# A two-layer graph and mixture-of-experts kernel: type planes and edge offsets made ahead, logits lagging by a step, block rows asked for a block ahead

## Chip, core and metric

One core of one Trainium2 chip runs the whole program in one launch. The metric is the device time of that launch in microseconds. Every float product is fp32; the small type planes are bf16.

## What is computed

6250 nodes with 256 features, 200000 edges sorted by target node, each with a source, a type (0 to 7) and a weight. Four layers, each added to its input:

```python
edge_index = jnp.stack([src, dst])
x = x + _L0_gnn_ref(_layernorm(x, axis=-1), src, dst, edge_weight, L0_gnn_weight)
x = x + _L0_ffn_ref(_layernorm(x, axis=-1)[None], ...)[0]
x = x + _L1_gnn_ref(_layernorm(x, axis=-1), L1_gnn_W, L1_gnn_W_root, L1_gnn_bias, edge_index, edge_type_8)
x = x + _L1_ffn_ref(_layernorm(x, axis=-1)[None], ...)[0]
```

- `_L0_gnn_ref`: rows `x[src] * weight` are summed by `dst`, then one 256x256 product.
- `_L0_ffn_ref`: all tokens share one routing (logits of the mean token) to two of eight experts of 256x512x256 with gelu, then a layer norm.
- `_L1_gnn_ref`: for each type r, the mean of `x[src]` over the edges of that type into the node, times `W[r]`, summed over r, plus `x @ W_root + bias`, relu.
- `_L1_ffn_ref`: every token picks its own two of eight experts by softmax(`x @ gate_w + gate_b`), and gets `sum of gate * (gelu(x @ w1 + b1) @ w2 + b2)`.

## The kernel before, in words

Nodes lie in 50 tiles of 128; two tiles make a step, so there are 25 steps. Edges are padded to 392 groups of 512 (four columns of 128), and 8 groups make a turn: 49 turns. The engines run the same loops side by side and meet at semaphores.

**Start.** SP loads x, the edge lists and weights. DVE normalizes x into `acc`; SP stores it as `table0` in five chunks (L509) and behind that fills two scratch buffers `xbuf` in DRAM with zero rows (L512, 16.5 MB). DVE casts the targets (`dst_f`, L971) and types, works out which turns belong to which step, and then counts `seg[0]["added"]` up by 8, on which POOL's first gather waits.

**Layer-0 gathers (260 to 2200 us and their start).** `pool_gather` (L251): for each group POOL waits until a slot of the ring of 8 is free (`added`) and ScalarE has copied the group's row numbers (`idx_slot`, L267), and issues four indirect gathers of 128 rows. ScalarE scales the rows by the edge weight. DVE (`dve_turn`) writes eight type columns beside the rows (`types`, L298), computes `rel_node`, the target less the tile's first node (L280), and a one-hot matrix S of it, 128x512 (L284). PE (`product`, L353) multiplies S by the rows into `bank[k % 2]`, DVE adds the result to `acc` (L309) and counts `added`. A group whose edges span two tiles goes through S, product and add a second time (`If hi > lo`). At a step's end the 256x256 product and statistics follow.

**Middle (2260 to 3060 us).** The shared experts, then `table1`: each node's row times each of the eight `W_rel`, stored for layer 1, and the root product into `acc`.

**Layer-1 gathers (3064 to 5193 us).** The same ring on `table1`, without scaling. Here the one-hot is weighted by the inverse count of the edge's (node, type): SP broadcasts the group's types to 24 partitions (`typ_rows`, L558, a ring of 2); DVE compares them with the partition's number modulo 8 (`lane8`) to a bf16 plane TT (L303); PE multiplies TT by `invT` for the tile (`inverse_counts`, L347) into bank 2 or 3; DVE makes S from that in four operations of 128x128 (L290). On DVE the order within a group is TT of the next group, `rel_node`, S, and the add of the group before.

At a step's end (`step`, `norm`, `read_logits`, `make_gates`) DVE adds relu and residual, takes statistics (L1230 to L1239), writes the normalized rows `q` (L1245); PE transposes q (L744), ScalarE copies it (L689), PE computes the logits (L858), DVE reads them (L1189), and makes two gates per token (to L1221). After 12 steps and after all, `place_set` works out where each token of the first and of the second set of tiles goes in `xbuf`, by expert.

**Expert blocks (5258 to 5794 us).** POOL scatters the rows to `xbuf` after its last gather. 63 blocks of 256 rows with one expert each follow. For block j SP asks for rows (L585), W1 (L573), bias (L577), W2 (L579), and stores block j-3 (L589); PE transposes block j+1 (L744), computes the hidden products of j (L895) and the output of j-1 (L908); DVE adds the bias (L1324). Three slots for rows and weights. Then POOL gathers each token's two rows back and DVE combines them.

## Time and profile before

| | us |
|---|---|
| median of 3 runs (5863.65 to 5867.95) | 5866.64 |
| the profiled execution's own time | 5867.87 |
| its span | 5866.0 |
| PE, POOL, DVE, ACT busy in it | 3772.8, 3289.9, 2266.4, 1440.8 |

How to read it: the profile's page gives busy time over the whole span, but the stages have different limits, so the rows below are taken by stage. A timeline row is start, length, engine, line, operation, what it writes and reads, and in brackets how long the engine sat idle before it and what ended that. SPq rows are DMAs as SP issues them. PE operations are merged where they follow closely (x8 is eight).

### The profile page before, as it was taken

What the parts mean: (1) busy time and instruction counts of PE and PEld (TensorE: products, weight loads), DVE (VectorE), ACT (ScalarE), POOL (GpSimd) and SP (SyncE); (2) the same over time, 40 slices, a digit from 0 to 9 for tenths busy, and PEclk for the clock granted to TensorE, in tenths of its full rate; (3) what the DMA queues carried; (4) which work ended last, traced back from release to release, by engine and by line L of the source; (5) the groups of instructions that cost most, each with busy time, mean ns of one, the idle gap of its engine ahead of it and who ended that gap; (6) DMA issues with size and microseconds to landing.
All of it is one profiled execution on the core that took longest, in us unless ns stands there. A gap on an engine that the chain in (4) does not pass through costs nothing.

```text
span 5866.0 us, 68218 instructions
## 1 busy us (share of the span) xinstructions
PE 3772.8 (64%) x14536; PEld 2716.2 (46%) x14537; DVE 2266.4 (39%) x6797; ACT 1440.8 (25%) x3474; POOL 3289.9 (56%) x3403
## 2 busy tenths in 40 slices
PE   0365666556556567999985556656565656549984
PEld 0244444444444444666654444444344434437773
DVE  4133333333333333222224555554554555530112
ACT  0244444443444432222220111010000010012221
POOL 3377777777777770000017777776666767671123
PEclk9688777878887878999997878777777877879997
DMA  6233333333333331111123333333333333346675
GB/s 232 78 102 103 103 102 102 101 102 101 101 102 102 102 101 63 60 69 66 63 83 113 110 111 113 113 107 99 100 98 97 105 101 111 105 142 228 223 230 180
DMA packets 322686, 663.04 MB, mean 113 GB/s; under 512 B 69643, under 2 KB 162317, under 8 KB 322262
## 3 DMA queue, kind: packets, MB, share of 16 engines
q0 software_dynamic: 160720, 440.09, 25.8%
q1 hardware_dynamic: 161794, 221.32, 11.2%
q14 instruction: 146, 1.20, 0.1%
q8 instruction: 26, 0.43, 0.0%
HBM read 566.24 MB, written 111.41 MB: 116 GB/s over the span
## 4 chain that ended last, share of the span: by engine, by line
PE 33%; POOL 19%; issue 14%; DVE 13%; DVEq 9%; DMA 6%; another core or an unknown queue 2%; ACT 2%; SPq 1%; POOLq 0%; ACTq 0%
POOL G L251 17%; PE bank L353 13%; PE bank L825 6%; DVE S L290 5%; DMA G<-xbuf 3%; PE bank L809 3%; PE bank L798 3%; DVEq L279 2%; PE bank L895 2%; PE bank L908 2%; DMA G<-table,idx_slot 2%; DVE rel_node L280 1%; PE bank L744 1%; DVEq L235 1%
## 5 line engine op out<-in xcount | busy, mean ns | idle before, releaser
L251 POOL DMA_INDIRECT G<-table,idx_slot x3136 | 3052.4, 973 | 1254.8 <-issue 950.4
L353 PE MATMUL bank<-G,S 128*128 128x264 f32 (+1 forms) x7040 | 2187.0, 467 | 1220.6 <-ACT G L270 552.5
L353 PEld LDWEIGHTS bank<-G,S 128*128 128x128 f32 x7040 | 1553.4, 231 | 1744.1 <-issue 1289.5
L309 DVE TENSOR_TENSOR acc<-acc,bank 128x264 f32 (+1 forms) x880 | 374.5, 426 | 1374.0 <-PE bank L353 1282.6
L270 ACT ACTIVATE G<-G,w_e 128x256 f32<-128x256 f32 x1568 | 666.6, 496 | 0.0
L290 DVE SCALAR_TENSOR_TENSOR S<-iota,rel_node,bank 128x128 f32<-128x128 f32 x1760 | 494.0, 343 | 196.8 <-PE bank L347 135.1
L449 POOL TENSOR_TENSOR ln_rs<-ln_ve,minus_half 128x2 f32<-128x2 f32 x50 | 34.8, 697 | 804.9 <-DVE ln_ve L1138 804.9
L347 PE MATMUL bank<-invT,TT 24*128 x1760 | 192.5, 240 | 433.8 <-DVE TT L303 433.8
L267 ACT COPY idx_slot<-idx 128x4 int32 x392 | 69.3, 193 | 1401.2 <-DMA G<-table,idx_slot 1381.9
L347 PEld LDWEIGHTS bank<-invT,TT 24*128 24x128 bf16 x1760 | 112.1, 102 | 592.2 <-issue 590.7
L825 PE MATMUL bank<-Wrel,hnT 128*128 128x512 f32 x800 | 351.6, 592 | 0.7 <-ACT hnT L663 0.7
L284 DVE TENSOR_TENSOR S<-iota,rel_node 128x512 f32<-128x512 f32 x440 | 305.5, 694 | 38.6 <-issue 9.5
L267 ACT COPY idx_slot<-src_i 128x4 int32 x392 | 74.5, 190 | 927.2 <-DMA G<-table,idx_slot 926.6
L280 DVE TENSOR_SCALAR rel_node<-dst_f,tile_base 128x4 f32 x880 | 215.4, 245 | 179.2 <-issue 179.2
L303 DVE TENSOR_SCALAR TT<-typ_rows,lane 24x512 bf16<-24x512 int32 x392 | 189.8, 493 | 218.8 <-issue 212.7
L476 POOL DMA_INDIRECT wx<-ybuf,wx x48 | 45.4, 946 | 338.7 <-DMA ybuf<-S 217.5
L895 PE MATMUL bank<-G 128*128 128x256 f32 x1008 | 233.5, 386 | 0.0
L825 PEld LDWEIGHTS bank<-Wrel,hnT 128*128 128x128 f32 x800 | 151.9, 190 | 170.9 <-issue 167.4
L1324 DVE TENSOR_TENSOR S<-bank,G 128x512 f32<-128x512 f32 x63 | 43.6, 692 | 484.1 <-PE bank L908 484.1
L908 PE MATMUL bank<-wx,qh 128*128 128x256 f32 x1008 | 227.7, 379 | 0.0
L669 ACT COPY Y<-bank 128x512 f32<-128x512 f32 x200 | 117.3, 586 | 425.1 <-PE bank L825 425.1
L908 PEld LDWEIGHTS bank<-wx,qh 128*128 128x128 f32 x1008 | 191.5, 190 | 26.0
(202 smaller groups left out, 2774.9 us busy)
## 6 DMA issues: line engine op xcount, KB each, us to landing
table<-Y SPq DMA_DIRECT2D x200, 256.0 KB, 2.0
G<-table,idx_slot POOLq DMA_INDIRECT x3136, 2.7
wx<-in_W SPq DMA_DIRECT2D x65, 512.0 KB, 5.8
G<-in_W SPq DMA_DIRECT2D x63, 512.0 KB, 6.7
typ_rows<-in_typ_flat SPq DMA_DIRECT2D x392, 48.0 KB
G<-xbuf SPq DMA_DIRECT2D x63, 256.0 KB, 6.3
ybuf<-S SPq DMA_DIRECT2D x63, 256.0 KB, 6.0
G<-in_b SPq DMA_DIRECT2D x63, 128.0 KB, 4.8
```

The lines of the kernel that those rows point to most:

```text
L251: pool.indirect_dma_start(G[:, k, j, 0:D], None, table[:, :], bass.IndirectOffsetOnAxis(ap=idx_slot[:, k, j:j + 1], axis=0),).then_inc(gat ...
L270: last = nc.scalar.activation(G0[:, k, j, 0:D], G0[:, k, j, 0:D], ACT.Copy, scale=w_e[:, bass.ds(g * 4 + j, 1)])
L280: nc.vector.tensor_scalar(rel_node[:, :], dst_f[:, bass.ds(g * 4, 4)], tile_base[:, bass.ds(t, 1)], None, ALU.subtract)
L284: return nc.vector.tensor_tensor(S[:, slot, :, :], iota[:, :].unsqueeze(1).to_broadcast([P, 4, P]), rel_node[:, :].unsqueeze(2).to_broadca ...
L290: last = nc.vector.scalar_tensor_tensor(out=S[:, slot, j, :], in0=iota[:, :], scalar=rel_node[:, j:j + 1], in1=ps[:, j * P:(j + 1) * P], o ...
L303: return nc.vector.tensor_scalar(TT[:, k % 2, :, :].rearrange("p j e -> p (j e)"), typ_rows[:, k % TYPE_RING, :], lane8[0:3 * R, :], None, ...
L309: return nc.vector.tensor_tensor(rows, rows, ps[:, 0:width], ALU.add)
L347: last = pe.matmul(ps[:, j * P:(j + 1) * P], TT[:, slot, j, :], invT[:, bass.ds(t * P, P)], start=True, stop=True)
L353: last = pe.matmul(ps[:, 0:width], S[:, slot, j, :], G[:, k, j, 0:width], start=(j == 0), stop=(j == 3))
L825: mm = pe.matmul(bank[4 + r % 2][:, :], hnT[:, k, t * P:(t + 1) * P], Wrel[:, k, r * 2 * D:(r + 1) * 2 * D], start=(k == 0), stop=(k == KD ...
L895: mm = pe.matmul(bank[2 + 2 * (j % 2) + u][:, v * TOK:(v + 1) * TOK], W1s[:, j % XR, k, f * P:(f + 1) * P], xT[:, j % 2, k, :], start=(k = ...
L908: mm = pe.matmul(bank[6 + j % 2][:, t * D:(t + 1) * D], qh[:, j % 2, f, t * P:(t + 1) * P], W2s[:, j % XR, f, :], start=(f == 0), stop=(f ...
```

## The change

Three things.

1. **Made ahead of the gathers.** `dst_rel` takes the place of `dst_f`: the target less the first node of the group's lowest tile, for all groups at once, from a broadcast load of `range_dram`. Only the second pass of a group that spans two tiles still computes `rel_node`. And DVE compares all types with r for r = 0 to 7, into two buffers `hot`; SP stores each as a row of `hot_dram`, ahead of the fills of `xbuf` on its queue. In layer 1 SP loads from it, for two groups at a time, three copies of eight rows into TT (a ring of 4 pairs). `typ_rows`, `lane8` and DVE's TT operation are gone.
2. **Lag.** In step b PE, ScalarE and DVE do the transposition, logits and gates of step b-1; step 0 stands ahead of the loop, and a `flush` behind the last. The first `place_set` comes after 13 steps and not 12.
3. **Rows a block ahead.** SP asks for the rows of block j+1 before the weights of block j.

```diff
 def dve_turn(dve, layer, i):
-            def one_hot(g, t, slot, inverse_counts, ps):
-                dve.drain()
-                nc.vector.tensor_scalar(rel_node[:, :], dst_f[:, bass.ds(g * 4, 4)], tile_base[:, bass.ds(t, 1)],
-                                        None, ALU.subtract)
+            def one_hot(g, rel, slot, inverse_counts, ps):
                 dve.drain()
...
                     last = nc.vector.scalar_tensor_tensor(
-                        out=S[:, slot, j, :], in0=iota[:, :], scalar=rel_node[:, j:j + 1],
+                        out=S[:, slot, j, :], in0=iota[:, :], scalar=rel(j, 1),
                         in1=ps[:, j * P:(j + 1) * P], op0=ALU.is_equal, op1=ALU.mult)
...
-                dve.wait_ge(rows_in[k % TYPE_RING], i * (16 * (ring // TYPE_RING)) + 16 * (k // TYPE_RING + 1))
-                return nc.vector.tensor_scalar(TT[:, k % 2, :, :].rearrange("p j e -> p (j e)"),
-                                               typ_rows[:, k % TYPE_RING, :], lane8[0:3 * R, :], None,
-                                               ALU.is_equal).then_inc(sg["TT"], 1)
...
-                    one_hot(g, lo, k % 2, lambda: dve.wait_ge(sg["W"], i * ring + (k + 1)),
+                    one_hot(g, lambda j, n: dst_rel[:, bass.ds(g * 4 + j, n)], k % 2, lambda: dve.wait_ge(sg["W"], i * ring + (k + 1)),
                             bank[2 + k % 2]).then_inc(sg["S"], 1)
 def pe_turn(pe, layer, i):
-                    pe.wait_ge(sg["TT"], i * ring + (k + 2 + TYPE_RING))
-                    inverse_counts(bank[2 + (k + 1) % 2], ranges[k + 1][0], (k + 1) % 2).then_inc(sg["W"], 1)
+                    pe.wait_ge(types_in[(k + 1) // 2], i * 48 + 48)
+                    inverse_counts(bank[2 + (k + 1) % 2], ranges[k + 1][0], k + 1).then_inc(sg["W"], 1)
 SP
+            for r in range(R):
+                sp.wait_ge(s["hot_ready"], r + 1)
+                sp.dma_start(hot_dram[r].rearrange("(p c) -> p c", p=P), hot[:, r % 2, :]).then_inc(hot_out[r % 2], 16)
...
-                    sp.wait_ge(seg[1]["TT"], g + 1)
-                    sp.dma_start(typ_rows[:, k % TYPE_RING, :], typ_flat.rearrange("(a g) -> a g", a=1)
-                                 [:, bass.ds(g * GE, GE)].to_broadcast([3 * R, GE])).then_inc(rows_in[k % TYPE_RING], 16)
+            with sp.Fori(0, TURNS) as i:
+                for h in range(TYPE_RING):
+
+                    sp.wait_ge(seg[1]["added"], i * RINGS[1] + (2 * h + 2))
+                    for part in range(3):
+                        sp.dma_start(TT[part * R:(part + 1) * R, h, :, :].rearrange("p j e -> p (j e)"),
+                                     hot_dram[:, bass.ds(i * RINGS[1] * GE + h * 2 * GE, 2 * GE)]).then_inc(types_in[h], 16)
...
-            sp.wait_ge(s["place_ready"], 1)
+            sp.wait_ge(sent[0], 32 * len(SETS[0]))
+            sp.wait_ge(s["place_ready"], 2)
+            load_rows(0)
             for j in range(NBLK):
...
-                load_rows(j)
+                if j + 1 == SET_FIRST[1]:
+                    sp.wait_ge(sent[1], 32 * len(SETS[1]))
+                if j + 1 < NBLK:
+                    load_rows(j + 1)
                 load_weights(j)
 DVE, start
+            v.tensor_scalar(lo_base, all_lo[:, :, 0], float(P), None, ALU.mult)
+            dve.drain()
+            v.tensor_tensor(dst_rel[:, :].rearrange("p (g j) -> p g j", j=4), dst_rel[:, :].rearrange("p (g j) -> p g j", j=4),
+                            lo_base.unsqueeze(2).to_broadcast([P, NG, 4]), ALU.subtract)
...
+            for r in range(R):
+                if r >= 2:
+                    dve.wait_ge(hot_out[r % 2], 16 * (r // 2))
+                v.tensor_scalar(hot[:, r % 2, :], types_flat, float(r), None, ALU.is_equal).then_inc(s["hot_ready"], 1)
 
             dve.drain().then_inc(seg[0]["added"], RINGS[0])
 DVE, layer 1
-            def step(b):
+            def step(b, lagged=True):
                 turns_of_step(dve, b, lambda i: dve_turn(dve, 1, i))
-                norm(b)
-                read_logits(b)
-                make_gates(b)
+                residual(b)
+                if lagged:
+                    read_logits(b - 1)
+                norm(b, q_used=lagged)
+                if lagged:
+                    make_gates(b - 1)
 PE, layer 1
-            def step(b):
+            def step(b, lagged=True):
                 turns_of_step(pe, b, lambda i: pe_turn(pe, 1, i))
-                transpose_q(b)
-                logit_products(b)
+                if lagged:
+                    transpose_q(b - 1)
+                    logit_products(b - 1)
```

How the order on the engines changes, at three places. DVE, one group of layer 1, before (TT is the type plane, `rel_node` the offset, S the weighted one-hot, ISA a register instruction):

```order
L303 TENSOR_SCALAR TT<-typ_rows,lane 24x512
L280 ISA
L280 TENSOR_SCALAR rel_node<-dst_f,tile_base 128x4
L320 REGISTER_ALU
L290 SCALAR_TENSOR_TENSOR S<-iota,rel_node,bank 128x128 x4
L309 ISA
L309 TENSOR_TENSOR acc<-acc,bank 128x256
```

The same place now:

```order
L292 ISA
L292 SCALAR_TENSOR_TENSOR S<-iota,dst_rel,bank 128x128
L292 ISA
L292 SCALAR_TENSOR_TENSOR S<-iota,dst_rel,bank 128x128
L305 ISA
L305 TENSOR_TENSOR acc<-acc,bank 128x256
```

TT and `rel_node` have gone, and the four S operations (two are shown) have a register instruction each ahead of them. DVE at the end of a layer-1 step, before (`sd`, `rs` and `q` belong to the normalized rows, `logits` and `gcol` to the gates):

```order
L1239 TENSOR_SCALAR sd<-mv 128x2
L1241 RECIPROCAL rs<-sd 128x2
L1245 TENSOR_SCALAR q<-acc,mv,rs 128x256 x2
L1189 TENSOR_TENSOR logits<-bank,gbb 128x16
L1192 TENSOR_REDUCE gcol<-logits 128x2
L1194 TENSOR_TENSOR gs<-logits,gcol 128x16
L1201 TENSOR_REDUCE gcol<-gs 128x2
```

The same place now:

```order
L1269 TENSOR_SCALAR sd<-mv 128x2
L1219 TENSOR_TENSOR logits<-bank,gbb 128x16
L1222 TENSOR_REDUCE gcol<-logits 128x2
L1224 TENSOR_TENSOR gs<-logits,gcol 128x16
L1273 RECIPROCAL rs<-sd 128x2
L1280 TENSOR_SCALAR q<-acc,mv,rs 128x256 x2
L1231 TENSOR_REDUCE gcol<-gs 128x2
```

The logits, now those of the step before, are read ahead of this step's `q`. SP at the start of the expert blocks, before (G from xbuf is a block's rows, the others its weights and bias):

```order
L585 DMA G<-xbuf 128x2x256
L415 TENSOR_LOAD wx
L416 ISA
L573 DMA G<-in_W_1 128x2x512
L577 ISA
L577 DMA G<-in_b_1 128x256
L579 DMA wx<-in_W_1 128x4x256
L585 DMA G<-xbuf 128x2x256
```

The same place now:

```order
L596 DMA G<-xbuf 128x2x256 x2
L419 TENSOR_LOAD wx
L420 ISA
L584 DMA G<-in_W_1 128x2x512
L588 ISA
L588 DMA G<-in_b_1 128x256
L590 DMA wx<-in_W_1 128x4x256
L596 DMA G<-xbuf 128x2x256
```

Two blocks' rows stand ahead of the first weights, and from there on each row load is for one block later than before.

## Rows read from the trace of the kernel before

**Rows 1.** Windows: stretch, length, busy PE, PEld, DVE, ACT, POOL; PEclk, DMA share, GB/s.
```profile
100.00:240.00 140.00, 18.87 (x40) 12.57 (x40) 7.34 (x20) 10.40 (x26) 20.96 (x21) 0.68 0.19 71
260.00:2200.00 1940.00, 1171.24 (x3707) 833.09 (x3706) 720.85 (x1921) 814.99 (x2022) 1479.85 (x1506) 0.79 0.35 102
3064.00:5193.00 2129.00, 1285.59 (x5543) 912.42 (x5544) 1112.76 (x3750) 195.27 (x554) 1511.77 (x1569) 0.77 0.37 106
5292.00:5776.00 484.00, 438.88 (x2083) 372.56 (x2082) 60.46 (x105) 130.78 (x290) 66.51 (x70) 0.99 0.71 231
```
**Rows 2.** POOL's gathers, layer 0 then 1: busy, mean; idle; then min/median/max ns.
```profile
L251 POOL DMA_INDIRECT G<-table,idx_slot x1506 | 1479.8, 983 | 458.8 <-issue 446.6 <-DVE acc L309 11.9 <-ACT idx_slot L267 0.3
...
L251 POOL DMA_INDIRECT G<-table,idx_slot x1568 | 1511.6, 964 | 642.8 <-issue 472.3 <-DVE acc L309 162.6 <-ACT idx_slot L267 7.9
...
L251 POOL DMA_INDIRECT G<-table,idx_slot x1568: 940/946/1333, 3064.7 to 5191.4; - x196
```
**Rows 3.** Timeline of the start, DVE, SP's queue and POOL.
```profile
50.10 0.98 DVE L971 CAST dst_f<-wx 128x1568 f32<-128x1568 int32 x1
50.44 3.10 SPq L512 DMA_DIRECT2D xbuf<-in_x  x2
...
60.58 1.18 POOL L251 DMA_INDIRECT G<-table,idx_slot  x1 [14.96 <-issue]
...
246.97 1.13 POOL L251 DMA_INDIRECT G<-table,idx_slot  x1 [15.50 <-ACT idx_slot L267]
```
**Rows 4.** DMA issues of the page: count, KB each, median us to landing.
```profile
table<-Y SPq DMA_DIRECT2D x200, 256.0 KB, 2.0
```
**Rows 5.** Timeline of DVE over a step's end in layer 1.
```profile
4309.48 0.47 DVE L303 TENSOR_SCALAR TT<-typ_rows,lane 24x512 bf16<-24x512 int32 x1
4310.16 0.23 DVE L280 TENSOR_SCALAR rel_node<-dst_f,tile_base 128x4 f32 x1 [0.22 <-issue]
...
4319.13 0.42 DVE L309 TENSOR_TENSOR acc<-acc,bank 128x256 f32 x1 [1.79 <-PE bank L353]
...
4326.58 0.17 DVE L1189 TENSOR_TENSOR logits<-bank,gbb 128x16 f32<-128x16 f32 x1 [3.33 <-PE bank L858]
...
4339.32 1.05 DVE L303 TENSOR_SCALAR TT<-typ_rows,lane 24x512 bf16<-24x512 int32 x2 [6.69 <-issue]
...
4341.04 1.12 DVE L290 SCALAR_TENSOR_TENSOR S<-iota,rel_node,bank 128x128 f32<-128x128 f32 x4 [0.17 <-issue]
...
4354.80 0.42 DVE L309 TENSOR_TENSOR acc<-acc,bank 128x256 f32 x1 [0.20 <-issue]
```
**Rows 6.** Timelines of POOL and of PE around the same step.
```profile
4263.88 0.94 POOL L251 DMA_INDIRECT G<-table,idx_slot  x1 [10.70 <-DVE acc L309]
...
4356.12 0.94 POOL L251 DMA_INDIRECT G<-table,idx_slot  x1 [10.98 <-DVE acc L309]
...
4311.90 1.99 PE L353 MATMUL bank<-G,S 128*128 128x256 f32 x8 [0.41 <-DVE S L290]
...
4342.29 3.78 PE L353 MATMUL bank<-G,S 128*128 128x256 f32 x8 [1.17 <-DVE S L290]
```
**Rows 7.** Timelines: a long gather of layer 1, and one of layer 0.
```profile
3859.96 0.47 DVE L303 TENSOR_SCALAR TT<-typ_rows,lane 24x512 bf16<-24x512 int32 x1
3860.08 1.17 POOL L251 DMA_INDIRECT G<-table,idx_slot  x1 [0.30 <-DVE acc L309]
...
268.53 0.69 DVE L284 TENSOR_TENSOR S<-iota,rel_node 128x512 f32<-128x512 f32 x1
268.77 1.27 POOL L251 DMA_INDIRECT G<-table,idx_slot  x1 [0.30 <-issue]
```
**Rows 8.** PE's waits, 5292 to 5776 us (sum, times, longest); then the timeline.
```profile
PE bank L744 <- DMA G<-xbuf: 45.1, 47, 4.5
...
5302.11 0.53 SPq L585 DMA_DIRECT2D G<-xbuf  x1
...
5308.13 0.66 PE L744 MATMUL bank<-ident,G 128*128 128x128 f32 x4 [2.00 <-DMA G<-xbuf]
```

More of the change, by code:

```diff
@@ L20 @@
 TURNS = NG // RINGS[1]
-TYPE_RING = 2
+TYPE_RING = 4
 R = 8
@@ L227, in gnn_ffn_two_layers @@
         y_back = [[sem(f"y_back{n}_{k}") for k in range(YGR[n])] for n in range(2)]
-        rows_in = [sem(f"rows_in{k}") for k in range(TYPE_RING)]
+        types_in = [sem(f"types_in{k}") for k in range(TYPE_RING)]
+        hot_out = [sem(f"hot_out{k}") for k in range(2)]
         gathered = [[sem(f"gathered{layer}_{k}") for k in range(RINGS[layer])] for layer in range(2)]
         seg = [{n: sem(f"{n}{layer}") for n in names.split()}
-               for layer, names in enumerate(("idx scaled S mm added Sx mmx", "idx S mm added Sx mmx W Wx TT"))]
+               for layer, names in enumerate(("idx scaled S mm added Sx mmx", "idx S mm added Sx mmx W Wx"))]
         def turn_ranges(eng, regs, i):
@@ L317, in dve_turn @@
                     lo, hi = ranges[k]
-                    if 1 <= k < ring - 1:
+                    if layer == 0 and 1 <= k < ring - 1:
                         types(k + 1)
-                    one_hot(g, lo, k % 2, lambda: dve.wait_ge(sg["W"], i * ring + (k + 1)),
+                    one_hot(g, lambda j, n: dst_rel[:, bass.ds(g * 4 + j, n)], k % 2, lambda: dve.wait_ge(sg["W"], i * ring + (k + 1)),
                             bank[2 + k % 2]).then_inc(sg["S"], 1)
@@ L395, in turns_of_step, with steps @@
                     turn(i)
-        def steps(eng, step, place_set):
-            first = 0
+        def steps(eng, step, flush, place_set):
+            step(0, lagged=False)
+            first = 1
             for n, last in enumerate(SET_STEPS):
@@ L402, in steps @@
                     step(b)
+                first = last
+                if last == NB:
+                    flush()
                 place_set(n)
-                first = last
         extra_dve = nc.vector.alloc_register("extra_dve")
@@ L872, in rank_products @@
                           start=True, stop=True).then_inc(s["rank_ps"], 1)
-            steps(pe, step, rank_products)
+            steps(pe, step, flush, rank_products)
             pe.wait_ge(s["place_ready"], 2)
@@ L1315, in place_set @@
                 dve.drain().then_inc(s["place_ready"], 1)
-            steps(dve, step, place_set)
+            steps(dve, step, flush, place_set)
             def add_block_bias(j):
```

107 lines of the change are left out of this document (63 added, 44 removed).

## Prediction

> **What bounds the kernel now.** I read the profile by stages, first the table of windows, then who keeps whom waiting in each. In the two gather stages POOL is the longest engine: each of 392 groups of 512 edges is four indirect gathers. A gather costs 0.946 us at the median and 0.30 us to the next [rows 2], so a stage of 1568 can't be shorter than 1568 x 1.246 = 1954 us. The layer-0 window (1506 gathers in 1940 us) holds 64 us above this price, 55 of them in gathers that last longer than 0.946 (1479.8 - 1506 x 0.946): POOL hardly waits there [rows 1, 2]. The layer-1 window is 2129 us, 175 above 1954: 28 are longer gathers (1511.6 - 1568 x 0.946), and some 146 are waits, nearly all for the vector engine's add, which frees the slot of a gathered group [rows 2]. So in layer 1 the bound changes hands: DVE and PE work at times as one chain that is slower than POOL. In the last stage but one, the expert blocks, PE is busy 438.9 of 484 us [rows 1], and the missing 45.1 are 47 waits for the rows of a block [rows 8].
>
> **Part 1, the start.** What is added lies ahead of the first gather, on the path. DVE subtracts the tile base from all 1568 offsets (a broadcast product, then a two-input pass): a one-input pass over 1568 columns takes 0.98 us [rows 3], the two-input one I take as twice that, so 2.5 us. Then it makes eight planes of about 1.0 us. Two buffers: from the third on each waits until SP has stored the plane two before. A store of 256 KB lands in 2.0 us [rows 4], so 392 KB in 3.0 by size, plus 0.4 to issue; a round of two planes takes 1.0 + 0.4 + 3.0 = 4.4, and there are three rounds: 13. Sum 2.5 + 2 + 13 = 17.5: the first gather goes from 60.6 to 78. On SP's queue the two fills of xbuf now stand behind the last plane: asked for at 50.4 before [rows 3], now at about 77. Their tail matters: from 100 to 240 us the DMA engines are only 19% busy [rows 1], yet POOL's gathers wait for slots, and its normal pace begins at 246.97 only [rows 3]. Before, the fills still queued behind the table's stores for some 5 us; so their end moves by some 23 us, not 27. But the first gathers now start level with the fills and not after, and I give them one group more (5 us) landed by then. **+18 us**; 10 if stores land quicker, 30 if each takes 5 us.
>
> The tail itself has a reason that the Trainium skill names, in DMA: Bandwidth & Descriptors, section on why a DMA increments its semaphore by 16: a copy is spread over the largest number of engines up to 16 that divides its outer dimension, which for the first fill (62 pieces) is 2. The busy share of 0.19 in rows 1 agrees with two engines plus gathers. Since the change leaves the 62, the tail moves and does not shrink; by the row alone the same follows.
>
> **Part 2, layer 0.** One small operation per group goes from DVE (0.23 us and its gap). POOL doesn't wait for DVE there, so: nothing. What can move is where DVE's 128x512 one-hot falls. The row at 268.77 is a gather of 1.27 us, begun while that operation runs [rows 7]; such gathers make the 55 us of excess. The operation now comes some 0.3 us earlier against the gathers, out of some collisions and into others. **0**, with -25 (half of the excess) to +60 (twice it) as bounds.
>
> **Part 3, layer 1.** Take the period between two of the long waits, 4263.88 and 4356.12: 92.2 us for 16 groups, in which POOL works 81.2 and waits 11.0 [rows 6]. What leaves DVE's side of it:
> - Per group TT (0.47) and rel_node (0.23) go, about 1.0 us with their gaps (4309.48 to 4310.39, and a gap behind) [rows 5]. In a backlog DVE sets the pace and PE stands idle for 0.41 us before each product of 1.99 [rows 6]; with the counts between them the cycle is some 2.7. Then PE is next, at 2.7 - 0.4 = 2.3 a group. So 0.4 x 12 groups = 5 us.
> - At the step's end DVE waits 3.33 us for the logits of this very step [rows 5]. With the lag PE transposes the step before's q while DVE makes the residual: about 3.0.
> - At a turn's start two TT and a rel_node stand before the first S (4339.32 to 4341.04, 1.7 us [rows 5]): 1.7, twice a step, 3.4.
> - After a group that spans two tiles the next S comes after TT and rel_node: 1.3, twice: 2.7.
>
> Together 14 us, so the chain needs 78 us where POOL needs 16 x 4.98 = 79.8. It stays close: the hole between the step's last add (4319.13) and the add that frees the next slot (4354.80) is 35.7 us and shrinks to about 28; the ring holds 8 groups, 40 us. I leave 2 us of wait in each of eight steps with two double groups, and 9 for the placing of the first set, which interrupts DVE once: 25 us of the 146 stay, **-121**.
> - The other part is the long gathers. At 3860.08 a gather lasts 1.17 us, issued 0.12 us after a TT began [rows 7]. TT and rel_node being gone, I take 24 of the 28 us: **-24**.
>
> The Trainium skill, SBUF — State Buffer, section "SBUF: two separate sides", says that the vector engine's fast two-port modes, and to GpSimd's reads also its operations with two SBUF inputs, lock a port pair that GpSimd needs. The trace agrees for both kinds [rows 7] (TENSOR_SCALAR in layer 1, TENSOR_TENSOR in layer 0). By it the 24 us are real, and the risk of part 2 too.
>
> Costs here: every S operation now reads its column at a register offset, so one register instruction stands ahead of each of four, where none did. The gap before rel_node, with its register instruction, is 0.22 us [rows 5]. Hidden under the S before it, it costs nothing, which I take; exposed, 4 x 0.22 = 0.9 a group. The type loads go from two of 48 KB to three small ones per two groups on SP, which has nothing else; they are asked for six groups ahead of use (over 14 us), and nobody waits. The last step has one gate computation more, but its placement is needed only when POOL has scattered the first set, some 60 us after the last gather. Nothing.
>
> **Part 4, the blocks.** Rows of block j+1 were asked for after block j-3 was stored, one block's work (8 us) before their transposition: asked for at 5302.11, waited for until 5308.13, 2.00 us idle [rows 8]. Now they are asked for a block earlier, while their slot is already free; the need for a landing of 6 us is met with 6 us in hand. So the 45.1 us of waits go, less 3 for what the faster pace (DMA busy 0.71 to 0.77 [rows 1]) brings back; and the first block gets its second block of rows before 1.1 MB of weights and not behind: 3. **-45**, from -20 to -50. What comes behind the last block stays.
>
> **Sum.** The profiled execution took 5867.9 us (median 5866.6, so the same). 18 + 0 - 121 - 24 - 45 = -172: **5696 us**, -2.9%.
>
> **Rivals.**
> - A: DVE stays the bound in layer 1. If the register instructions are exposed (0.9 us a group), DVE's cycle is 1.7 + 0.9, back near 2.7, and of the 14 us only the 9 at boundaries remain: 83 against POOL's 79.8. The 3 to 5 us come back as waits in the fuller steps, about 60 in all: 5756. For it: a register instruction does cost a visible gap where it stands alone. Against: between S operations DVE is busy and its sequencer free.
> - B: layer 0 gets more collisions, +60: 5756. For it: the gathers and DVE run in fixed phase to each other. Against: as many leave as enter.
> - C: the rows land no earlier, since DMA is the limit in the blocks: no 45: 5741. Against: the DMA engines' busy share is 0.71 there and would become 0.77 [rows 1].
> - D, slower: PE's clock. In layer 1 the granted clock is 0.77; a product takes 3.78 us right after a pause (1.2 GHz) and 1.99 later in a run (2.4 GHz) [rows 6]. When PE waits for gathers more often it may stay at the low level and catch up at 4.2 us a group, not 2.3. From 3.5 us a group on, the chain (78 + 13 x 1.2 = 94) is slower than now, and the gain turns; at 4.2 it is 102 a step, 10 over now in 24 steps: 5868 + 240 + 18 - 45 = 6081. Against: while it has a backlog it runs without pauses, and that raised the clock before.
> - E: the change doesn't do what it says in layer 1, since DVE waits as long for the older logits (PE still comes last, after the last product): 3 us a step come back, a third of them as waits, 25: 5720, inside the range.
>
> **Chances.** Forecast and E together (5650 to 5740) 0.68; A 0.11; B 0.08; C 0.07; D 0.03; better than 5650 (all stalls gone, fast stores) 0.03. To leave out under 0.2 the range is **5650 to 5770**. About 0.2% (12 us) is what a measurement here tells from nothing. Slower by more needs D or three bad terms at once: 0.04; within 0.2%: 0.02; faster: 0.94.
>
> **What would show it.** First gather at 78 us and POOL's even pace from about 265; the layer-1 gathers over 1980 us and not 2128, their mean at 0.950 and not 0.964; DVE's cycle in a backlog 2.3 us, with PE never waiting for S; no PE wait for xbuf rows over 1 us after the third block. Wrong would be: DVE cycles of 2.7, products of 3.8 us in the middle of a backlog, or a longer layer-0 window than 1940 us for 1506 gathers.

## The result and the profile after

| | before | after |
|---|---|---|
| median of 4 runs each, us | 5865.15 (5857.45 to 5867.95) | 5646.93 (5643.18 to 5652.93) |
| ratio, 95% interval | | 0.9631 (0.9614 to 0.9648) |
| profiled execution, span us | 5866.0 | 5643.8 |

The change saves 3.7%, 218 us; the forecast was 5696, and its range began at 5650. The direction and the mechanism of each stage were right but for layer 0, which was put at nothing; the time lies just below the range. Between the two traces the stages differ so (differences of the starts and ends of the gathers):

| stage | before | after | difference | forecast |
|---|---|---|---|---|
| POOL's even pace begins at | 246.97 | 269.02 | +22.1 | +18 |
| layer 0 from the 61st gather to the last | 1940.9 | 1925.2 | -15.6 | 0 |
| layer-1 gathers, first to last | 2127.8 | 1963.9 | -163.8 | -145 |
| last gather to the end | 673.5 | 609.2 | -64.3 | -45 |

The windows of the profile after; columns as in [rows 1]: stretch, length, busy PE, PEld, DVE, ACT, POOL, granted clock, DMA share, GB/s.

```profile
100.00:240.00 140.00, 15.42 (x32) 10.10 (x32) 4.93 (x12) 9.92 (x26) 26.68 (x29) 0.73 0.26 96
270.00:2200.00 1930.00, 1185.54 (x3722) 853.12 (x3721) 629.06 (x1547) 821.94 (x2045) 1469.79 (x1511) 0.78 0.35 103
3070.00:5035.00 1965.00, 1256.76 (x5540) 901.67 (x5540) 841.25 (x2952) 214.84 (x563) 1484.71 (x1569) 0.78 0.38 110
5238.00:5660.00 422.00, 333.72 (x1632) 293.47 (x1629) 77.68 (x145) 101.41 (x224) 94.44 (x99) 0.92 0.70 225
```

In layer 1 DVE is busy 841 us where it was 1113, and POOL's 1568 gathers fill their window but for the 0.30 us between two. POOL's groups of instructions after, layer 0 from 270 us and layer 1 (busy, mean ns, idle time and its causes), answer to [rows 2]:

```profile
L256 POOL DMA_INDIRECT G<-table,idx_slot x1515 | 1473.6, 973 | 461.5 <-issue 448.7 <-DVE acc L305 12.8
...
L256 POOL DMA_INDIRECT G<-table,idx_slot x1568 | 1484.7, 947 | 505.8 <-issue 486.5 <-DVE acc L305 17.8 <-ACT idx_slot L272 1.5
```

The 162.6 us of idle time put down to DVE's add are 17.8, and most of these are the ordinary 0.30 us. The mean gather of layer 1 is 947 ns, and the median is 946: of 139 gathers that took over 1 us, 14 are left. In layer 0 the mean is 973 and was 983.

The timeline of the start after, DVE, SP's queue and POOL, answers to [rows 3]:

```profile
52.69 1.79 DVE L999 TENSOR_TENSOR dst_rel<-dst_rel,S 128x1568 f32<-128x1568 f32 x1
...
62.14 1.79 DVE L1025 TENSOR_SCALAR inv_room<-inv_room 128x1568 bf16<-128x1568 int32 x2
63.08 11.53 SPq L520 DMA_DIRECT2D hot_dram<-inv_room  x8
65.49 1.97 DVE L1025 TENSOR_SCALAR inv_room<-inv_room 128x1568 bf16<-128x1568 int32 x2 [1.56 <-DMA hot_dram<-inv_room]
...
74.65 1.45 SPq L523 DMA_DIRECT2D xbuf<-in_x  x2
75.31 1.18 POOL L256 DMA_INDIRECT G<-table,idx_slot  x1 [29.50 <-issue]
...
269.02 0.95 POOL L256 DMA_INDIRECT G<-table,idx_slot  x1 [18.36 <-ACT idx_slot L272]
```

Planes come in rounds of two, 3.4 us apart (62.14, 65.49, 68.87, 72.25), and POOL starts at 75.31. The fills are asked for 24.2 us later than before, their last packet ends 21.9 us later (238.9 before, 260.8 after, by the DMA packets of the traces), and the even pace begins 22.1 later.

A step's end in layer 1 after, first on DVE and then on PE, answers to [rows 5, 6]:

```profile
4319.45 0.42 DVE L305 TENSOR_TENSOR acc<-acc,bank 128x256 f32 x1 [4.93 <-PE bank L354]
4320.19 0.69 DVE L1260 SCALAR_TENSOR_TENSOR acc<-acc,wx  x1 [0.32 <-issue]
4322.42 0.17 DVE L1219 TENSOR_TENSOR logits<-bank,gbb 128x16 f32<-128x16 f32 x1
...
4328.99 0.34 DVE L1251 COPY wx<-gs 128x16 f32 x1 [0.17 <-issue]
4335.86 1.12 DVE L292 SCALAR_TENSOR_TENSOR S<-iota,dst_rel,bank 128x128 f32<-128x128 f32 x4 [6.53 <-issue]
...
4311.96 1.99 PE L354 MATMUL bank<-G,S 128*128 128x256 f32 x8
4316.28 3.02 PE L354 MATMUL bank<-G,S 128*128 128x256 f32 x8 [2.33 <-DMA G<-table,idx_slot]
```

DVE reads the logits without a wait. PE's product at 4311.96 follows on the one before it without waiting for S, and the next, at 4316.28, waits for gathered rows: the backlog has been worked off before the step ends. Before, PE still waited for S at this point [rows 6]. That is the margin which the forecast did not see.

### The profile page after: what moved, and what is told of

It reads as the page before. It is cut to its first block, busy times and chain, and to the rows that moved or that the text cites. A ratio compares the mean times of both kernels' runs of the same rounds, so it can differ in the third digit from the quotient of the medians.

```text
span 5643.8 us, 66880 instructions
## 1 busy us (share of the span) xinstructions
PE 3745.4 (66%) x14536; PEld 2727.8 (48%) x14537; DVE 1907.7 (34%) x5629; ACT 1461.3 (26%) x3485; POOL 3246.7 (58%) x3403
## 4 chain that ended last, share of the span: by engine, by line
PE 36%; POOL 31%; issue 15%; DVE 5%; DMA 4%; DVEq 3%; ACT 3%; another core or an unknown queue 2%; POOLq 1%; ACTq 0%; SPq 0%
POOL G L256 30%; PE bank L354 12%; PE bank L844 6%; PE bank L919 4%; PE bank L932 4%; PE bank L817 3%; PE bank L828 3%; DMA G<-table,idx_slot 3%; ACT G L275 1%; PE bank L763 1%; PE bank L348 1%; POOL xbuf L467 1%; POOL G L480 1%; PE bank L850 1%
## 5 line engine op out<-in xcount | busy, mean ns | idle before, releaser
L256 POOL DMA_INDIRECT G<-table,idx_slot x3136 | 3008.6, 959 | 1141.1 <-issue 978.7
L354 PE MATMUL bank<-G,S 128*128 128x264 f32 (+1 forms) x7040 | 2210.4, 473 | 1541.1 <-ACT G L275 837.9
L354 PEld LDWEIGHTS bank<-G,S 128*128 128x128 f32 x7040 | 1574.9, 234 | 2052.0 <-issue 1566.2
L292 DVE SCALAR_TENSOR_TENSOR S<-iota,dst_rel,bank 128x128 f32<-128x128 f32 x1568 | 441.0, 343 | 316.8 <-issue 291.9
L286 DVE TENSOR_TENSOR S<-iota,dst_rel 128x512 f32<-128x512 f32 x392 | 272.4, 695 | 64.3 <-issue 64.3
L348 PE MATMUL bank<-inv_room,qh 24*128 x1760 | 188.9, 240 | 86.8 <-issue 86.8
L348 PEld LDWEIGHTS bank<-inv_room,qh 24*128 24x128 bf16 x1760 | 113.6, 103 | 241.8 <-issue 241.8
L919 PEld LDWEIGHTS bank<-G 128*128 128x128 f32 x1008 | 188.8, 192 | 27.7 <-issue 4.1
L817 PE MATMUL bank<-h0T,wx 128*128 128x256 f32 x800 | 182.6, 387 | 16.9 <-ACT h0T L663 16.9
L828 PE MATMUL bank<-Wsel,hT 128*128 128x256 f32 x800 | 179.3, 382 | 12.8 <-ACT hT L669 12.8
```

What stands on the lines that cost most here:

```text
L256: pool.indirect_dma_start(G[:, k, j, 0:D], None, table[:, :], bass.IndirectOffsetOnAxis(ap=idx_slot[:, k, j:j + 1], axis=0),).then_inc(gat ...
L286: return nc.vector.tensor_tensor(S[:, slot, :, :], iota[:, :].unsqueeze(1).to_broadcast([P, 4, P]), rel(0, 4).unsqueeze(2).to_broadcast([P ...
L292: last = nc.vector.scalar_tensor_tensor(out=S[:, slot, j, :], in0=iota[:, :], scalar=rel(j, 1), in1=ps[:, j * P:(j + 1) * P], op0=ALU.is_e ...
L348: last = pe.matmul(ps[:, j * P:(j + 1) * P], TT[:, k // 2, k % 2 * 4 + j, :], invT[:, bass.ds(t * P, P)], start=True, stop=True)
L354: last = pe.matmul(ps[:, 0:width], S[:, slot, j, :], G[:, k, j, 0:width], start=(j == 0), stop=(j == 3))
L817: mm = pe.matmul(bank[1 + u % 2][:, v * TOK:(v + 1) * TOK], Wsel1[:, n, k, f * P:(f + 1) * P], h0T[:, k, :], start=(k == 0), stop=(k == KD ...
```

## The experiments

The kernels ran beside the kernel before, each group on one chip; chips differ by a few us, so each time has its ratio to the kernel before with it (the change: 0.9631).

**1. The rows of a block alone.** From the kernel before, SP's part 4 of the change and nothing else:

```
+            load_rows(0)
             for j in range(NBLK):
...
-                load_rows(j)
...
+                if j + 1 < NBLK:
+                    load_rows(j + 1)
                 load_weights(j)
```

> The kernel before with part 4 alone: the rows of block j+1 are asked for at block j. The forecast took 45 us for this, from the row of PE's waits for the rows (45.1 us, 47 waits). Theory S (the row is too small): while the rows are missing the weight loads stand too (64.9 us, 51 waits, in the row of PEld), and the pipe has to fill again after each wait, so the whole 64.9 us go: block period 7.35 us even, last stage 61 to 65 us shorter, 5866 - 63 = 5803. Rival (the row of PE is right and the other 19 us of the changed kernel come from elsewhere, such as the scatters or the tail): 5866 - 45 = 5821.

Measured: 5800.1 us, 0.9888 (0.9872 to 0.9905), -62 us on the median of 5862.2. Theory S holds. The first row is PE's window over the blocks in this run, the second the row of waits that the forecast did not read, from the trace of before, 5292 to 5776 us:

```profile
5262.00:5710.00 448.00, 447.34 (x2180) 393.31 (x2179) 61.99 (x108) 138.53 (x305) 88.35 (x92) 0.99 0.81 266
```

```profile
PEld bank L744 <- DMA G<-xbuf: 64.9, 51, 4.9
```

PE is busy 447.3 of 448 us, and from the third block on each takes 7.35 us without exception, where it took 8.2 at the median. The stretch from the last gather to the end is 609.5 us and was 673.5. The row of PE [rows 8] counts 45.1 us, that of the weight loads 64.9 for the same line. A matmul's record runs on for a while after its weight load, so the loads stand idle sooner than PE's row shows; this reading of the 20 us between the rows is argued, and what is measured is that 61.5 us went between the transpositions of 59 blocks, in this run and in the change alike.

**2. The lag alone**, on the kernel before: the change's `steps`, `residual`, `norm`, `flush` and the steps of PE and ACT, with TT, rel_node and the block rows as they were.

```
...
-                norm(b)
-                read_logits(b)
-                make_gates(b)
+                residual(b)
+                if lagged:
+                    read_logits(b - 1)
+                norm(b, q_used=lagged)
+                if lagged:
+                    make_gates(b - 1)
...
```

> The kernel before with the lag alone: in layer 1 the transposition of q, the logits and the gates of a step are made in the step after it. The working of the forecast gives the lag 3.0 of the 14 us per step that leave the chain, in some 16 steps that have waits: -48 us, 5818, all of it in waits of POOL in layer 1. Rival: DVE waits as long for the older logits, 0. Rival 2: the lag is the larger part of the 164 us (the hole at the step's end is what empties the ring), -90 or more. Layer 0 stays at 1940 us, the blocks stay as before.

**3. The change without the lag**: the same lines the other way round, from the changed kernel.

> The changed kernel without the lag: logits and gates of a step in that step, as before. By the forecast's sum the chain then needs 78 + 3 = 81 us a step against POOL's 79.8, so about 1.5 us of wait come back in some 16 steps: +25 us, 5672. Rival (the shorter cycle of 2.3 us carries it all, the ring of 8 groups covers a hole of 31 us): 0 to +5. Rival 2 (the hole at the step's end counts most): +60 or more.

Measured: 2 gave 5772.3 us, 0.9840 (0.9823 to 0.9858), -90 us; 3 gave 5653.8 us, 0.9643 (0.9627 to 0.9660), +7 us on the change. Both expectations taken from the forecast's sum missed, -48 and +25: of the first run Rival 2 holds, and the second comes nearest to the rival that expected 0 to +5. So the parts don't add: on the old kernel the lag is worth 90 us, on top of the other parts 7 by the medians, which the intervals of the ratios (0.9643 and 0.9631) don't tell from nothing. POOL in layer 1, with the lag alone, then in the change without it:

```profile
L251 POOL DMA_INDIRECT G<-table,idx_slot x1568 | 1507.7, 962 | 546.7 <-issue 479.7 <-DVE acc L309 60.6 <-ACT idx_slot L267 6.4
```

```profile
L256 POOL DMA_INDIRECT G<-table,idx_slot x1568 | 1488.8, 949 | 509.1 <-issue 487.3 <-DVE acc L305 21.2 <-ACT idx_slot L272 0.6
```

Waits of over 0.4 us sum to 145.5 us before, 45.1 with the lag alone, 5.1 without it in the change, 2.2 in the change. Once the DVE and PE chain needs less than POOL, more gain buys nothing. The table has the pieces of one step's end: from the residual, DVE's first operation behind the step's last add, to the add that frees the next slot. They are medians over the steps behind the placing that have two double groups (a double group is one whose edges span two tiles, so that it goes through S, product and add twice):

| us | before | lag alone | change without lag | change |
|---|---|---|---|---|
| residual to last gate operation | 12.8 | 8.6 | 12.3 | 9.0 |
| from there to the first S | 8.2 | 7.8 | 3.9 | 6.7 |
| first S to the add of the second group | 13.8 | 11.9 | 12.7 | 11.2 |
| sum from residual | 34.8 | 28.3 | 28.9 | 27.2 |

The lag takes 4.2 us out of the step's end, where the forecast had 3.0, and 1.9 us behind it, which the forecast did not have. The latter goes with PE's clock. PE behind the pause at the step's end, before and then with the lag alone:

```profile
4342.29 3.78 PE L353 MATMUL bank<-G,S 128*128 128x256 f32 x8 [1.17 <-DVE S L290]
4346.00 0.60 PE L347 MATMUL bank<-invT,TT 24*128 x4
4347.82 3.68 PE L353 MATMUL bank<-G,S 128*128 128x256 f32 x8 [1.22 <-DVE S L290]
```

```profile
4374.42 3.71 PE L353 MATMUL bank<-G,S 128*128 128x256 f32 x8 [1.12 <-DVE S L290]
4378.06 0.39 PE L347 MATMUL bank<-invT,TT 24*128 x4
4379.67 1.99 PE L353 MATMUL bank<-G,S 128*128 128x256 f32 x8 [1.22 <-DVE S L290]
```

The first product is at the low level (3.7 us, 1.2 GHz) in both; the second runs at it before and at the high level (1.99 us, 2.4 GHz) with the lag. So it is in all four comparable steps after the placing with the lag alone, and in none of five before. In the change it is so in four steps of five, and without the lag in two of five, so the lag does not decide it alone. Why the clock rises one product sooner is not shown; PE's idle time ahead is not shorter (13.4 us before, 14 with the lag alone).

**4. A branch.** In the change without the lag the way from the last gate operation to the first S is 3.9 us, and 6.7 in the change. The difference lies behind DVE's branch back to the head of the step loop. From that branch to the next instruction it takes 2.7 to 3.6 us in both layer-1 loops of the kernels before, changed and with the lag alone (0.03 or 0.04 us where the loop ends and the branch is not taken), and 0.23 us in one loop alone, the second of experiment 3. There it hides a part of what the missing lag costs, some 3 us a step. To see whether the address of the code is the cause, 50 register moves were put behind the placing of set 0:

```
+                for _ in range(50 if n == 0 else 0):
+                    dve.reg_mov(filler, 0)
```

> The changed kernel without the lag, as before, and 50 register moves on DVE after the placing of set 0, run once (under 4 us), which put the code of the loop over steps 12 to 24 of layer 1 at other addresses. In the run without them DVE's branch back to the head of that loop takes 0.23 us; in its other loop, and in both loops of the kernels before, changed and with the lag alone, 2.8 to 3.5 us. Theory A (where the loop's code lies decides, and the 0.23 was what held the loss by the missing lag down to 7 us): the branch takes 3 us again, the hole in the steps with two double groups is 32 instead of 29 us, waits of 2 to 4 us before gathers come back in 6 or more steps: 5654 + 10 to 25 = 5664 to 5679. Rival B (something of the unlagged order, not the address, makes it short): the branch stays at 0.23 us, 5654 to 5658.

Measured: 5647.9 us, 0.9633 (0.9620 to 0.9647); the branch stays at 0.23 us. Theory A falls for this shift, and its rival is right on the branch; what makes the branch short stays open. With experiment 3 this says that the lag in the finished change is worth 1 to 7 us by the medians, in a code where the branch is short, and no run shows what it is worth where it is long.

**5. The small operation ahead of S back**, in both layers; TT stays out.

```
+                    dve.drain()
+                    nc.vector.tensor_scalar(rel_node[:, :], dst_rel[:, bass.ds(g * 4, 4)], tile_step[:, NT - 1:NT],
+                                            None, ALU.subtract)
-                    one_hot(g, lambda j, n: dst_rel[:, bass.ds(g * 4 + j, n)], k % 2, lambda: dve.wait_ge(sg["W"], i * ring + (k + 1)),
+                    one_hot(g, lambda j, n: rel_node[:, j:j + n], k % 2, lambda: dve.wait_ge(sg["W"], i * ring + (k + 1)),
```

> The changed kernel with the small operation before each S back (4 columns less a column that holds 0, in both layers); TT stays out, the lag stays. Layer 0 then has the order of the kernel before on DVE. Theory (phase): the 15.6 us that layer 0 got faster came from where the 128x512 operation falls against the gathers, so they come back: gathers of layer 0 at 1940 us and not 1925. Rival (layer 0 got faster because of what is not on DVE, such as the fills' tail ending elsewhere): layer 0 stays at 1925. Layer 1: 0.3 us a group more on DVE, hidden where PE is next at 2.3 us: waits of POOL at most 20 us. Together 5647 + 16 + 0 to 20 = 5663 to 5683.

Measured: 5669.1 us, 0.9667 (0.9651 to 0.9684), +21 us. Layer 0 from the 61st gather takes 1946.1 us (before 1940.9, change 1925.2); layer 1 takes 1969.1, 5 more. In this trace the ordinary gather takes 0.949 us and in that of the change 0.946. It is 0.949 in eight of the fourteen traces, for what reason stays open, and makes 4 to 5 us in each layer: that is the 5 us of layer 1, and of the 21 in layer 0 some 15 are collisions. So 0.23 us a group on an engine that nobody waits for cost 15 us. Where they come from can be read off the records: for every 128x512 one-hot from 290 to 2190 us, the time since the start of the gather before it, how many there are, and how much longer than 0.946 us the next gather lasts (the mean, us).

| one-hot begins after the gather's start | before | change | with rel_node |
|---|---|---|---|
| 0.0 to 0.6 us | 214, +0.00 | 204, +0.00 | 214, +0.00 |
| 0.6 to 1.0 us | 42, +0.02 | 126, +0.09 | 41, +0.02 |
| 1.0 to 1.2 us | 146, +0.34 | 72, +0.33 | 150, +0.35 |
| over 1.2 us | 19, +0.16 | 20, +0.18 | 12, +0.00 |

A one-hot that starts in the last quarter microsecond ahead of the next gather makes this one last a third of a microsecond longer on average. With rel_node twice as many fall there as without. Taken finer, by how long before the gather the one-hot starts, the trace of the change has +0.50 us at 0.05 to 0.10, +0.35 at 0.20 to 0.25, +0.25 at 0.30 to 0.35, +0.14 at 0.40 to 0.45, and nothing from 0.55 on; started under 0.05 us before the gather, most cost nothing. So what the gather gains in length is the part of the one-hot (0.69 us) that still runs after the gather's start, less some 0.12 us.

**6. What kind of operation collides.** Three runs. First, one operand of layer 0's one-hot in PSUM:

```
-                        S[:, slot, :, :], iota[:, :].unsqueeze(1).to_broadcast([P, 4, P]),
+                        S[:, slot, :, :], bank[2][:, 0:P].unsqueeze(1).to_broadcast([P, 4, P]),
...
+            v.tensor_copy(bank[2][:, 0:P], iota[:, :])
```

> The changed kernel with one operand of layer 0's 128x512 one-hot (the counting row, 128 columns) kept in a PSUM bank instead of SBUF. In the kernels before and after, every long gather of layer 0 but a few is one at whose start this operation ran since 0 to 0.2 us; 35.4 of the 39.6 us of excess are beside it. Theory P (two inputs from SBUF hold a path that POOL needs): with one input from PSUM the excess falls to under 6 us, 5647 - 33 = 5614. Rival D (its length and time of start count, not where it reads): excess stays at 30 to 45, 5647.

Measured: 5616.0 us, 0.9564 (0.9548 to 0.9580), 31 us better than the change by the medians, 39 by the ratios. DVE's one-hot and POOL's gathers of layer 0 from 270 us in this run:

```profile
L286 DVE TENSOR_TENSOR S<-bank,dst_rel 128x512 f32<-128x512 f32 x384 | 265.7, 692 | 68.5 <-issue 68.5
...
L256 POOL DMA_INDIRECT G<-table,idx_slot x1515 | 1437.6, 949 | 461.9 <-issue 455.2 <-DVE acc L305 6.4 <-ACT idx_slot L272 0.3
```

The operation lasts as long as before (692 ns, 695 in the change) at the same place; only where one input is read is new, and the mean gather falls from 973 to 949 ns, which is the ordinary gather of this trace. From the 61st gather on, those over 1 us go from 156 to 10, and one-hots start as often as before in the last half microsecond ahead of a gather and lengthen none. Rival D is out. The Trainium skill says this in SBUF — State Buffer, section "SBUF: two separate sides": a vector operation with two SBUF inputs holds, against a GpSimd operation that reads SBUF, a port pair that both need. Experiment and page agree.

Then one more operation per group in layer 1 of the changed kernel, with its source in SBUF (the kind of TT), and then in PSUM (the 24x512 read from `bank[6]`). The edit of the first:

```
+                    if layer == 1:
+                        nc.vector.tensor_scalar(inv_room[32:56, 0:GE], idx1[32:56, 0:GE], minus_half[32:56, 0:1], None,
+                                                ALU.is_equal)
```

> The changed kernel, and in layer 1 one operation more per group on DVE ahead of S: TENSOR_SCALAR of 24x512 from int32 in SBUF to bf16 in SBUF, the kind of TT, whose result nobody reads. Theory P (what made 139 gathers of layer 1 long was this operation's hold on a path that POOL shares): long gathers come back, excess over 0.946 us some 20 to 28 us where it is 1.4 now; and 0.5 us a group more on DVE brings back 0 to 20 us of waits: 5647 + 20 to 45 = 5667 to 5692. Rival L (it was the load of the whole chain, or rows coming in for TT by DMA, that made gathers long): excess stays under 5 us.

> The same as the run with the SBUF source, but the extra operation reads 24x512 fp32 from a PSUM bank and writes bf16 to SBUF. Theory P (the kind of operation counts, two fast ports into SBUF, and not that DVE is busy): excess of the long gathers stays at 1 to 5 us though DVE is busy for as long or longer; the time is 5647 plus only what waits come back, 5647 to 5670. Rival D (any operation of DVE that runs at a gather's start makes it long): excess 20 us or more, as with the SBUF source.

Measured: 5673.0 us, 0.9657 (0.9641 to 0.9673), and 5677.9 us, 0.9665 (0.9649 to 0.9682). POOL in layer 1, source in SBUF, then in PSUM:

```profile
L256 POOL DMA_INDIRECT G<-table,idx_slot x1568 | 1495.8, 954 | 524.3 <-issue 491.1 <-DVE acc L305 28.0 <-ACT idx_slot L272 5.2
```

```profile
L256 POOL DMA_INDIRECT G<-table,idx_slot x1568 | 1486.3, 948 | 547.9 <-issue 479.0 <-DVE acc L305 65.2 <-ACT idx_slot L272 3.7
```

With the SBUF source 67 gathers are over 1 us, and the excess of all over 0.946 us is 12.5 us. With the PSUM source, though the operation lasts 0.743 us against 0.475, it is 15 gathers and 3.0 us, as in the change (14). Of the 12.5 us some 4.5 are the ordinary gather, 0.949 in the first run; the long ones make 8. The kind decides again: 121 of the 392 operations that read PSUM start in the last 0.4 us ahead of a gather, and none lengthens one. But 12.5 is under the 20 to 28 that theory P gave: here, too, the phase counts. Of the 392 TT of the kernel before, 92 start 0.1 to 0.2 us ahead of a gather, and of the extra operations 10. What the second run loses it loses in waits for DVE's longer cycle, 46 us of them; by its median it is 8 us above the 5670 that was expected at most, by its ratio inside.

**7. The start.** First the planes beside the gathers:

```
+            dve.drain().then_inc(seg[0]["added"], RINGS[0])
             for r in range(R):
...
-            dve.drain().then_inc(seg[0]["added"], RINGS[0])
```

> The changed kernel with the slots of layer 0 given free ahead of the eight planes, so that POOL's first gathers run beside the planes. Theory T (the fill with 62 pieces ends at the same time whatever POOL does, and it sets when POOL's even pace begins, 269): first gather back at some 62 us, but the pace still begins at 265 to 269 and the time stays within 5 us of 5647. Rival G (the gathers' start counts): 5647 - 15 = 5632.

Measured: 5658.1 us, 0.9635 (0.9619 to 0.9652): no gain by the ratio (the median is 11 us above the change, but the kernel before ran 6 us slower on this chip as well). The first gather starts at 64.04, 11 us sooner, and the even pace begins at 282.98 with three groups more done: the same progress at the same time. Theory T holds; the wait for the planes was free, and the later fills cost the 22 us. Then the fills' cut:

```
             for n in range(2):
-                sp.dma_start(xbuf[n].rearrange("(a p) d -> a p d", p=P),
-                             x[NP - P:NP, :].unsqueeze(0).to_broadcast([2 * SET_BLKS[n], P, D])).then_inc(s["xbuf_clear"], 16)
+                rows = SET_BLKS[n] * BLK // 64
+                sp.dma_start(xbuf[n].rearrange("(a p) d -> a p d", p=rows),
+                             x[NP - rows:NP, :].unsqueeze(0).to_broadcast([64, rows, D])).then_inc(s["xbuf_clear"], 16)
```

> The changed kernel with both fills of xbuf cut into 64 pieces each (of 124 and of 128 rows) where set 0's fill had 62 pieces of 128 rows. Theory K (the tail to 269 us comes from 62 pieces being spread over 2 of the 16 DMA engines, which the gathers then queue behind): the fill of set 0 lands before 140 us, the six waits of POOL from 125 to 269 us (129.7 us in all) shrink to under 30: 5647 - 100 to 125 = 5522 to 5547. Rival M (16 MB have to be written, whatever the cut, and gathers share the memory with them): less than 40 us.

Measured: 5543.7 us, 0.9450 (0.9434 to 0.9465), -103 us on the change. The window from 100 to 240 us and the last waits of POOL at the start in this run:

```profile
100.00:240.00 140.00, 74.32 (x255) 54.86 (x256) 41.57 (x101) 58.08 (x148) 92.13 (x97) 0.85 0.53 167
```

```profile
126.23 0.94 POOL L256 DMA_INDIRECT G<-table,idx_slot  x1 [10.78 <-DVE acc L305]
139.37 0.94 POOL L256 DMA_INDIRECT G<-table,idx_slot  x1 [8.44 <-ACT idx_slot L272]
```

```profile
xbuf<-in_x SPq DMA_DIRECT2D x1, 7936.0 KB, 29.8
```

97 gathers where the change has 29, DMA share 0.53 for 0.26, waits of 19 us in all for 130. The fill of 7936 KB lands in 29.8 us, and the packets of both fills end at 130.6 us; cut in 62 pieces it went on to 260.8. In the change the DMA share from 140 to 150 us, in which no gather is issued, is 0.13, and two engines of 16 would be 0.125. It is the rule on the outer dimension that the prediction cites (DMA: Bandwidth & Descriptors, of the Trainium skill, section "Why a DMA increments its semaphore by 16 and not by 1"), and this run bears it out.

Last, a version that beats both: the planes beside the gathers, the fills as 63 copies of 256 KB, one every six groups of layer 0, and then the counting row in PSUM as well.

```
+            for m in range(NBLK):
+                n = int(m >= SET_BLKS[0])
+                at = (m - n * SET_BLKS[0]) * BLK
+                sp.wait_ge(seg[0]["added"], 6 * m + 16)
+                sp.dma_start(xbuf[n][at:at + BLK, :].rearrange("(a p) d -> a p d", p=16),
+                             x[NP - 16:NP, :].unsqueeze(0).to_broadcast([16, 16, D])).then_inc(s["xbuf_clear"], 16)
...
```

> The changed kernel with the fills of xbuf as 63 copies of 256 KB, one every six groups of layer 0, and the planes beside the first gathers. Theory K: no tail at all, first gather at 64 us and even pace from there: layer 0 ends 121 + 11 us sooner, less 0 to 10 us for gathers that meet a copy: 5647 - 125 to 140 = 5507 to 5522. Rival M: each copy of 256 KB beside gathers holds POOL up for 1 us or more in its turn: 63 and more come back, 5570 or slower.

> The run with the spread fills, and the counting row of layer 0 in PSUM as in the run before (that gave 31 us): if the two gains lie on different pieces of the path, they add: 5507 to 5522 less 33 to 45 (more collisions go, since POOL now never waits at the start) = 5465 to 5490. Rival: with POOL at its pace DVE or ACT is next in layer 0 and less than half of the 31 us is left.

Measured: 5520.1 us, 0.9407 (0.9391 to 0.9423), and 5482.5 us, 0.9343 (0.9327 to 0.9358). The even pace begins with the first gather at 63 us, a copy lands in 3.2 us (median), and layer 0 keeps its 1926 us: Theory K holds, and of Rival M nothing is seen. The two gains add: between these two runs, on one chip, the row in PSUM gives 38 us, and both together give 164 on the change by the medians. The window of layer 0 in the last:

```profile
64.00:2034.00 1970.00, 1193.52 (x3780) 857.88 (x3780) 655.23 (x1580) 842.92 (x2096) 1492.32 (x1568) 0.79 0.40 114
```

Of these 1970 us, 1568 x 1.246 = 1954 are POOL's own price; 16 us are left above it.

## Why the prediction was wrong, point by point

Three terms failed, and all three the same way: the 25 us of waits that were kept in layer 1 (2.2 were left), the blocks' 45 us, sized by the wrong row (64 were saved), and layer 0, put at nothing (16 were saved). The first two were mechanisms rightly named and too small in size; for the third the step failed by which collisions leave and enter in equal number.

**The start, +18 forecast, +22 measured.** The rounds of planes were oversized (3.4 us against 4.4: a store of 392 KB lands in 2.4 us, 3.0 was scaled from the table's store), so the first gather came at 75.3 and not at 78. That mattered not at all: experiment 7 shows that the path goes through the fills. The mis-sized term is the "one group more": exactly 13 groups were done when the tail ended, as before. Without this allowance the working gives 23.

**Layer 0, 0 forecast, -16 measured.** The mechanism was named, and experiments 5 and 6 confirm it: collisions of the two-input one-hot with a gather's start. The step that failed is "out of some collisions and into others", taken as zero since "as many leave as enter": 0.3 us sooner left 72 of 146 one-hots in the costly stretch. That more left than entered is how these two loops happen to fall against each other, and no working shows that it had to come so. The bounds of -25 and +60 held. What could have been done blind: [rows 7] give the price of one collision; the distribution of the one-hots' starts against the gathers' can be taken from the trace of before.

**Layer-1 waits, -121 forecast, -143 measured.** The mechanism was right: the chain of DVE and PE was slower than POOL, and now is not. The working said 78 us of chain against 79.8. Then it kept 25 us of waits as a reserve, and this term failed: 2.2 us stayed, all behind the placing of set 0, for which 9 were kept. The chain itself can't be seen where POOL does not wait for it, but by the pieces measured it shrank by more than 14 us in two turns: 0.47 and not 0.4 us a group (2.72 to 2.25), so 5.6; the step's end 4 and not 3; two turns' starts 1.7 each, as forecast; behind the pause 2.6, of which the forecast had 1.3 for the double group; the other double group 1.3. That is 17, so an estimate of 75 against 79.8. (The lag alone checks the sum: 92.2 - 6.5 = 85.7, and two of its waits, before the gathers at 4300.7 and 4386.3, stand 85.6 apart.) Part of it, the product that is back at 1.99 us sooner, was not in the sum. Since it came in four steps of five, and for a reason that is open, that part is luck.

**Long gathers of layer 1, -24 forecast, -27 measured.** Right: the 139 gathers over 1 us became 14, and experiment 6 brings a part of them back with an operation of TT's kind and not with one that reads PSUM.

**Blocks, -45 forecast, -64.3 measured.** Right in mechanism, as experiment 1 shows with nothing else changed; the term was sized from PE's row of waits, 45.1 us, where PEld's row, 64.9, was the one to take. The 3 us to come back at the faster pace did not come back: the DMA share rose to 0.81 in experiment 1, and from the third block on no wait returned.

**The rivals.** A did not come: the register instructions stay hidden (S x4 still takes 1.12 us, products follow on each other). C and D did not come; a product at the low level still stands behind each pause, as before, but not in a backlog. E fell too: the logits are there. B's mechanism came with the other sign.

The terms of the forecast sum to -172, the stages measured to -222. Of these 50 us, 19 are the blocks, 19 layer 1 (22 of waits and 3 of long gathers, less 6 that come back because a gap of 0.30 us stands where each of 21 waits stood), 16 layer 0, less 4 for the start.

## What to carry to other kernels

When data come late to PE, size the wait by the row of the weight loads too: here that row, the larger, was the right one. A chain that has been made faster than its bound gives no more: ask for each part what it would bring alone and on top of the rest, and do not keep waits in the sum for which the working has no place. An operation on an engine that nobody waits for can still be dear through when it starts: look at how much of it still runs after the starts of the engine that shares its path, and take one operand from PSUM where that is possible.

## What was not expected of the hardware

- A two-input operation of 0.69 us, both from SBUF, lengthens a gather that starts up to 0.5 us after it by what is left of it, less some 0.12 us: by 0.52 us at the most, and by nothing if it starts more than 0.55 us before. With one input from PSUM the loss is gone (39.6 us of excess in layer 0 become 4.4, of which the long gathers make 0.9).
- Behind DVE's branch back to the head of a long loop the next instruction follows after 2.7 to 3.7 us in 26 layer-1 loops of fourteen traces and after 0.23 in the other two, for what reason stays open. The Trainium skill gives about 108 ns for a compare and branch (Advanced Engine Details and Errata, section "Control Flow Timing"); the 0.23 us are near it, the 3 us are not.
- After a pause PE's second product of a step was back at 2.4 GHz in four steps of four with the lag alone and in none of five before, though PE had been idle no shorter; in the change in four of five, without the lag in it in two of five. What decides it stays open.
- A fill of 7936 KB in 62 pieces, asked for at 74.7 us, went on to 260.8 us; in 64 pieces it took 29.8 us.
